# Tokens in runs of four per partition, epsilon on VectorE, and new issue lists in a graph-attention and expert kernel

### What does this kernel compute?

```python
def gnn(x, adj):                                  # 4 heads of 64
    q, k, v = (split_heads(x @ W) for W in (Wq, Wk, Wv))
    sim = einsum('bhid,bhjd->bhij', q, k) * 64 ** -0.5
    sim = where(adj[:, None], sim, -finfo.max)
    attn = softmax(sim, axis=-1)
    return merge_heads(einsum('bhij,bhjd->bhid', attn, v)) @ Wo + bo

def ffn(x):                                       # D = 256, 8 experts, hidden 1024
    n = layernorm(x, 1e-5) * ln_g + ln_b
    a = n @ attn_w.T + attn_b + x
    tok = a.reshape(2, 8, 512, 256)          # the token's place picks its expert
    h = gelu(tok @ fc1_w[e].T + fc1_b[e])
    y = h @ fc2_w[e].T + fc2_b[e]
    return gelu(y @ next_w.T + next_b)

x = x + gnn(layernorm(x), adj)
x = x + ffn(layernorm(x))
```

### What does the change do?

Token 4p + t now lies on partition p in row tile t, where it was token 128t + p, for x, the adjacency rows and the output. The keys come out of the transposes in the same new order, so the mask's columns are permuted as they are written: the mask is written in a row, and the adjacency bytes are read at a stride of four. The output stores still take one row tile each.

Epsilon is added to the variance on VectorE right behind the moments, where GpSimd did it, and for the second layer norm GpSimd takes two roots one after the other, each with its own semaphore, in place of one operation for both. The load of next_b is issued ahead of the square weights. All four lists are new. For GpSimd the whole list is shown, for VectorE its head; TensorE's and ScalarE's lists are left out here.

```diff
 DVE_ORDER = [
     ('stats1', 0, 0), ('stats1', 0, 1), ('normx', 0, 0), ('normx', 0, 1), ('wqkv', 0, 0), ('x', 0, 0),
-    ('wqkv', 0, 1), ('x', 0, 1), ('wqkv', 0, 2), ('stats1', 1, 0), ('k', 0, 0), ('q', 0, 0),
-    ('stats1', 1, 1), ('mask', 0, 0), ('mask', 0, 1), ('normx', 1, 0), ('normx', 1, 1), ('invert', 0, 0),
-    ('mask', 0, 2), ('mask', 0, 3), ('invert', 0, 1), ('q', 0, 1), ('invert', 0, 2), ('v', 0, 0),
-    ('mask', 0, 4), ('mask', 0, 5), ('split', 0, 0), ('invert', 0, 3), ('k', 0, 1), ('mask', 0, 6),
...
+    ('wqkv', 0, 1), ('x', 0, 1), ('stats1', 1, 0), ('k', 0, 0), ('q', 0, 0), ('normx', 1, 0),
+    ('wqkv', 0, 2), ('mask', 0, 0), ('mask', 0, 1), ('stats1', 1, 1), ('invert', 0, 0), ('mask', 0, 2),
+    ('mask', 0, 3), ('invert', 0, 1), ('q', 0, 1), ('invert', 0, 2), ('k', 0, 1), ('invert', 0, 3),
+    ('mask', 0, 4), ('mask', 0, 5), ('split', 0, 0), ('v', 0, 0), ('x', 1, 0), ('mask', 0, 6),
...
 POOL_ORDER = [
-    ('roots1', 0, 0), ('roots1', 0, 1), ('masks', 0, 0), ('roots1', 1, 0), ('roots1', 1, 1), ('divide', 0, 0),
-    ('fc1', 0, 0), ('divide', 0, 1), ('divide', 0, 2), ('fc1', 0, 1), ('fc1', 0, 2), ('divide', 0, 3),
-    ('divide', 0, 4), ('divide', 0, 5), ('divide', 0, 6), ('divide', 0, 7), ('masks', 1, 0), ('divide', 0, 8),
-    ('fc1', 0, 3), ('divide', 0, 9), ('xbo', 0, 0), ('divide', 0, 10), ('divide', 0, 11), ('divide', 0, 12),
-    ('divide', 0, 13), ('divide', 0, 14), ('fc2', 0, 0), ('fc2', 0, 1), ('divide', 0, 15), ('divide', 1, 0),
-    ('o', 0, 0), ('divide', 1, 1), ('fc2', 0, 2), ('divide', 1, 2), ('divide', 1, 3), ('wsq', 0, 0),
-    ('divide', 1, 4), ('o', 0, 1), ('divide', 1, 5), ('fc2', 0, 3), ('divide', 1, 6), ('divide', 1, 7),
-    ('divide', 1, 8), ('roots2', 0, 0), ('roots2', 0, 1), ('divide', 1, 9), ('xbo', 1, 0), ('divide', 1, 10),
-    ('divide', 1, 11), ('divide', 1, 12), ('wsq', 0, 2), ('divide', 1, 13), ('divide', 1, 14), ('divide', 1, 15),
-    ('o', 1, 0), ('o', 1, 1), ('roots2', 1, 0), ('roots2', 1, 1),
+    ('roots1', 0, 0), ('roots1', 0, 1), ('masks', 0, 0), ('roots1', 1, 0), ('divide', 0, 0), ('divide', 0, 1),
+    ('divide', 0, 2), ('roots1', 1, 1), ('fc1', 0, 0), ('divide', 0, 3), ('divide', 0, 4), ('divide', 0, 5),
+    ('divide', 0, 6), ('xbo', 0, 0), ('divide', 0, 7), ('divide', 0, 8), ('divide', 0, 9), ('divide', 0, 10),
+    ('divide', 0, 11), ('fc1', 0, 1), ('masks', 1, 0), ('divide', 0, 12), ('divide', 0, 13), ('divide', 0, 14),
+    ('wsq', 0, 0), ('divide', 0, 15), ('o', 0, 0), ('divide', 1, 0), ('divide', 1, 1), ('fc1', 0, 2),
+    ('fc1', 0, 3), ('divide', 1, 2), ('divide', 1, 3), ('divide', 1, 4), ('o', 0, 1), ('divide', 1, 5),
+    ('divide', 1, 6), ('roots2', 0, 0), ('divide', 1, 7), ('divide', 1, 8), ('roots2', 0, 1), ('divide', 1, 9),
+    ('divide', 1, 10), ('divide', 1, 11), ('divide', 1, 12), ('divide', 1, 13), ('fc2', 0, 0), ('divide', 1, 14),
+    ('divide', 1, 15), ('xbo', 1, 0), ('o', 1, 0), ('wsq', 0, 2), ('fc2', 0, 1), ('fc2', 0, 2),
+    ('o', 1, 1), ('fc2', 0, 3), ('roots2', 1, 0), ('roots2', 1, 1),
 ]
 
...
-        rstd_done = [sem(f"rstd_done{i}") for i in range(2)]
+        x_rstd_done, n_rstd_done, y_rstd_done = sem("x_rstd_done"), sem("n_rstd_done"), sem("y_rstd_done")
...
-            x_d = x.rearrange("b (t p) d -> b p t d", p=P)
-            adj_d = adj.rearrange("b (t p) k -> b p t k", p=P)
-            out_d = out.rearrange("b (t p) d -> b p t d", p=P)
+            x_d = x.rearrange("b (p t) d -> b p t d", t=QT)
+            adj_d = adj.rearrange("b (p t) k -> b p t k", t=QT)
+            out_d = out.rearrange("b (p t) d -> b p t d", t=QT)
...
             sp.dma_start(cols[:], columns).then_inc(cols_in, 16)
+            sp.dma_start(bnext_f32[:], b_next).then_inc(bnext_in, 16)
             sp.dma_start(w_raw_sq, w_sq.rearrange("w (c p) n -> p w c n", p=P)).then_inc(wsq_in, 16)
             sp.dma_start(bo_rows[:], b_o.partition_broadcast(P)).then_inc(bo_in, 16)
-            sp.dma_start(bnext_f32[:], b_next).then_inc(bnext_in, 16)
             sp.dma_start(adj_words[:, 1], adj_d[1]).then_inc(adj_in[1], 16)
...
                 for t in tiles:
                     last = V.bn_aggr(moments[:, 2 * b + which, t, :], stats[:, which, t, :])
                 last.then_inc(moments_done[which], 1)
+                tt = slice(HALF * u, HALF * (u + 1))
+                variance = moments[:, 2 * b + which, tt, 1]
+                wait_alone(dve, moments_done[which], at(2, b, u), dve_passed)
+                last = V.tensor_scalar(var_eps[:, 2 * b + which, 0, tt], variance, EPS, None, ALU.add)
+                if which == LN2:
+                    last = V.tensor_scalar(var_eps[:, 2 * b + which, 1, tt], variance, 1.0 + EPS, EPS * EPS, ALU.mult, ALU.add)
+                last.then_inc(eps_done[which], 1)
...
             def normalise_x(b, u):
-                dve.wait_ge(rstd_done[LN1], at(2, b, u))
+                dve.wait_ge(x_rstd_done, at(2, b, u))
...
             def normalise_y(b, u):
-                dve.wait_ge(rstd_done[LN2], at(2, b, u))
+                dve.wait_ge(y_rstd_done, at(2, b, u))
...
             def normalise_n(b, u):
 
 
-                dve.wait_ge(rstd_done[LN2], at(2, b, u))
+                dve.wait_ge(n_rstd_done, at(2, b, u))
...
-            def reciprocal_roots(b, u, which):
+            def reciprocal_root(b, u, which, part, done):
 
                 tt = slice(HALF * u, HALF * (u + 1))
-                wait_alone(pool, moments_done[which], at(2, b, u), pool_passed)
-                parts = 1 if which == LN1 else 2
-                last = G.tensor_scalar(var_eps[:, 2 * b + which, 0, tt], moments[:, 2 * b + which, tt, 1], EPS, None, ALU.add)
-                if which == LN2:
-                    last = G.tensor_scalar(var_eps[:, 2 * b + which, 1, tt], moments[:, 2 * b + which, tt, 1], 1.0 + EPS, EPS * EPS,
-                                           ALU.mult, ALU.add)
-                last.then_inc(eps_done[which], 1)
                 pool.wait_ge(eps_done[which], at(2, b, u))
-                G.tensor_tensor(rstd[:, 2 * b + which, 0:parts, tt], var_eps[:, 2 * b + which, 0:parts, tt], minus_half[:, 0:parts, tt],
-                                ALU.pow).then_inc(rstd_done[which], 1)
+                G.tensor_tensor(rstd[:, 2 * b + which, part, tt], var_eps[:, 2 * b + which, part, tt], minus_half[:, part, tt],
+                                ALU.pow).then_inc(done, 1)
 
             def x_roots(b, u):
-                reciprocal_roots(b, u, LN1)
+                reciprocal_root(b, u, LN1, 0, x_rstd_done)
 
             def x1_roots(b, u):
-                reciprocal_roots(b, u, LN2)
+                reciprocal_root(b, u, LN2, 1, n_rstd_done)
+                reciprocal_root(b, u, LN2, 0, y_rstd_done)
 
             def add_b_o(b, j):
                 if b == 0:
...
                 for t in range(QT):
-                    G.tensor_scalar(mask[:, b, t, :], adj_u8[:, b, t, :], -1.0, -MASKED, ALU.add,
+                    G.tensor_scalar(mask[:, b, t, :].rearrange("p (s k) -> p s k", s=QT),
+                                    adj_u8[:, b, t, :].rearrange("p (k s) -> p s k", s=QT), -1.0, -MASKED, ALU.add,
                                     ALU.mult).then_inc(mask_done, 1)
```

More of the change, by code:

```diff
@@ L38 @@
     ('xT', 0, 0), ('warm', 0, 0), ('warm', 0, 0), ('warm', 0, 0), ('xT', 0, 1), ('warm', 0, 0),
[L39 to L48, removed]
@@ L49 @@
-    ('nT', 0, 0), ('nT', 0, 1), ('turn', 1, 8), ('values', 1, 0), ('yT', 0, 0), ('yT', 0, 1),
-    ('attn', 0, 0), ('attn', 0, 1), ('scores', 1, 7), ('values', 1, 1), ('turn', 1, 9), ('turn', 1, 10),
+    ('warm', 0, 0), ('qk', 0, 0), ('qk', 0, 2), ('scores', 0, 0), ('qk', 0, 3), ('scores', 0, 1),
+    ('v', 0, 0), ('scores', 0, 2), ('turn', 0, 0), ('turn', 0, 1), ('xT', 1, 0), ('scores', 0, 3),
+    ('turn', 0, 2), ('v', 0, 1), ('scores', 0, 4), ('turn', 0, 3), ('xT', 1, 1), ('scores', 0, 5),
@@ new lines @@
+    ('turn', 0, 4), ('turn', 0, 5), ('qk', 1, 0), ('scores', 0, 6), ('turn', 0, 6), ('turn', 0, 7),
+    ('qk', 1, 1), ('values', 0, 0), ('scores', 0, 7), ('turn', 0, 8), ('turn', 0, 9), ('values', 0, 1),
+    ('scores', 1, 0), ('turn', 0, 10), ('qk', 1, 2), ('scores', 1, 1), ('turn', 0, 11), ('turn', 0, 12),
+    ('qk', 1, 3), ('turn', 0, 13), ('turn', 0, 14), ('scores', 1, 2), ('turn', 0, 15), ('values', 0, 2),
+    ('turn', 1, 0), ('scores', 1, 3), ('values', 0, 3), ('turn', 1, 1), ('scores', 1, 4), ('turn', 1, 2),
@@ L51 @@
+    ('v', 1, 0), ('scores', 1, 5), ('turn', 1, 3), ('turn', 1, 4), ('wo', 0, 0), ('turn', 1, 5),
+    ('wo', 0, 1), ('v', 1, 1), ('turn', 1, 6), ('shift', 0, 0), ('scores', 1, 6), ('turn', 1, 7),
+    ('values', 1, 0), ('nT', 0, 0), ('nT', 0, 1), ('scores', 1, 7), ('yT', 0, 0), ('turn', 1, 8),
+    ('yT', 0, 1), ('attn', 0, 0), ('attn', 0, 1), ('values', 1, 1), ('turn', 1, 9), ('turn', 1, 10),
     ('fc1', 0, 0), ('turn', 1, 11), ('turn', 1, 12), ('fc1', 0, 1), ('fc1', 0, 2), ('turn', 1, 13),
```

(53 more changed lines are left out.)

### Where does the old version spend its time?

The page is one execution under the profiler, slowest core; times in us unless marked ns, Lnnn a source line. Parts: engine busy times, 40 slices in busy tenths (PEclk is TensorE's granted clock), DMA queues, the critical chain, the costliest instruction groups (busy, mean ns, idle before and its releaser), DMA issues.

```text
span 151.3 us, 2439 instructions; the slowest of 8 cores (147.1 to 151.3 us)
## 1 busy us (share of the span) xinstructions
PE 142.3 (94%) x796; PEld 111.1 (73%) x796; DVE 103.6 (69%) x260; ACT 94.7 (63%) x190; POOL 64.8 (43%) x93
## 2 busy tenths in 40 slices
PE   6999983979999999998999999999999999999991
PEld 2477742847678676987777888889888888888891
DVE  1788974679999888999999655737863335532153
ACT  3063497298869968966499997792334498614331
POOL 2418419939977999797074633031600000000000
PEclk9999999699999999999999999999999999999999
DMA  4799830000080000000000000000000000000015
GB/s 140 196 270 214 212 121 0 0 0 0 4 256 25 0 0 2 4 0 0 0 0 4 0 0 0 0 2 4 2 0 0 0 0 4 0 0 0 35 41 202
DMA packets 6510, 6.58 MB, mean 44 GB/s; under 512 B 481, under 2 KB 6242, under 8 KB 6498
## 3 DMA queue, kind: packets, MB, share of 16 engines
q1 hardware_dynamic: 6498, 6.43, 15.2%
HBM read 5.38 MB, written 1.05 MB: 43 GB/s over the span
## 4 chain that ended last, share of the span: by engine, by line
PE 73%; DMA 11%; DVE 9%; issue 2%; POOL 2%; ACT 1%; SPq 1%; DVEq 0%
PE work_ps L422 26%; PE pT_ps L542 8%; PE score_ps L598 7%; PE pT_ps L598 7%; DMA w_raw<-in_w_fc 7%; PE score_ps L531 6%; PE o_ps L556 5%; PE o_ps L557 5%; DMA w_raw<-in_w_qkv 4%; PE work_ps L615 3%; PE work_ps L439 2%; DVE xT_lo L813 2%; PE work_ps L618 1%; DVE probs L898 1%; DVE wqkv_split L813 1%
## 5 line engine op out<-in xcount | busy, mean ns | idle before, releaser
L1044 POOL TENSOR_SCALAR probs<-probs,inv_total 128x512 f32<-128x512 f32 x32 | 21.9, 694 | 15.0 <-DVE inv_total L906 14.9
L695 ACT ACTIVATE probs<-probs,shift 128x512 f32<-128x512 f32 x32 | 22.9, 720 | 4.2 <-DVE shift L898 4.1
L813 DVE TENSOR_TENSOR pT_lo<-pT_ps,pT_hi 128x512 fp32r<-128x512 f32 x32 | 21.6, 681 | 4.7 <-ACT pT_hi L651 4.5
L898 DVE CUSTOM_DVE_ANT_0 probs<-score_ps,mask 128x512 f32<-128x512 f32 x32 | 21.2, 682 | 4.5 <-PE score_ps L531 4.2
L813 DVE TENSOR_TENSOR wqkv_split<-hid,qk 128x512 fp32r<-128x512 f32 x16 | 11.0, 688 | 16.4 <-ACT qk L651 16.3
L651 ACT ACTIVATE pT_hi<-pT_ps 128x512 fp32r<-128x512 f32 x32 | 18.4, 594 | 5.7 <-PE pT_ps L542 4.6
L542 PE MATMUL pT_ps<-ident,probs 128*128 128x128 f32 x128 | 18.8, 282 | 3.2 <-POOL probs L1044 2.6
L542 PEld LDWEIGHTS pT_ps<-ident,probs 128*128 128x128 f32 x128 | 14.6, 143 | 8.5 <-POOL probs L1044 4.6
L766 ACT ACTIVATE hid<-work_ps,cols 128x512 f32<-128x512 f32 x16 | 11.0, 685 | 10.9 <-PE work_ps L422 10.6
L531 PE MATMUL score_ps<-qk 64*128 64x512 f32 x96 | 16.0, 439 | 0.6 <-DVE shift L898 0.5
L556 PE MATMUL o_ps<-pT_hi,v_cat 128*128 128x512 f32 x32 | 13.3, 415 | 0.2 <-DVE o_f L927 0.2
(11 more groups left out here) (111 smaller groups left out, 329.6 us busy)
## 6 DMA issues: line engine op xcount, KB each, us to landing
w_raw<-in_w_fc SPq DMA_DIRECT2D x2, 1024.0 KB, 8.7
x_rows<-in_x SPq DMA_DIRECT2D x4, 256.0 KB, 5.3
w_raw<-in_w_qkv SPq DMA_DIRECT2D x3, 256.0 KB, 5.8
hid<-in_w_sq SPq DMA_DIRECT2D x1, 768.0 KB, 8.2
adj_words<-in_adj SPq DMA_DIRECT2D x2, 256.0 KB, 8.7
out<-mask SPq DMA_DIRECT2D x4, 128.0 KB, 1.7
out<-n_rows SPq DMA_DIRECT2D x4, 128.0 KB, 1.8
bo_rows<-in_b_o SPq DMA_DIRECT2D x1, 128.0 KB, 10.4
```

The lines of the kernel that those rows point to most:

```text
L695: A(probs[:, i, :], probs[:, i, :], ACT.Exp, bias=shift[:, i:i + 1], scale=-1.0, accum_out=total[:, i:i + 1]).then_inc(exp_done, 1)
L813: V.tensor_tensor(dst, src, f32(hi), ALU.subtract).then_inc(done, 1)
L898: V.tensor_tensor_reduce(out=probs[:, i, :], in0=score_ps[g % 2][:], in1=mask[:, b, t, :], scale=-SCALE, scalar=3.0e38, op0=ALU.add, op1=A ...
L1044: G.tensor_scalar(probs[:, i, :], probs[:, i, :], inv_total[:, i:i + 1], 1.0, ALU.mult, ALU.mult).then_inc(probs_done["pool"], 1)
```

### What were the times without the change?

| | before |
|---|---|
| median of 3 runs | 152.59 us |
| the profiled execution | 152.99 us |
| its span on the slowest core (core 5) | 151.3 us |
| spans of the eight cores | 147.1 to 151.3 us |
| TensorE matmul busy | 142.3 us (94%) |
| TensorE weight load busy | 111.1 us (73%) |
| VectorE busy | 103.6 us (69%) |
| ScalarE busy | 94.7 us (63%) |
| GpSimd busy | 64.8 us (43%) |
| DMA | 6510 packets, 6.58 MB |

### What was expected?

TensorE on the slowest of eight cores was taken as the bound, busy 142.3 of 151.3 us. Wait of 2.58 us plus 1.7 of clock made 4.3, of which 2.3 was counted, giving 150.3 us (148.6 to 152.3).

### Did it help?

New time over old: 0.9883, so faster.

The kernel after took 150.77 us, the median of 4 runs (150.06 to 151.56), beside 152.86 us for the kernel before; the ratio is 0.9883, with a 95% interval of 0.9835 to 0.9932. It is faster by 1.2%.

What follows compares the result with a forecast made beforehand.

Steps and rivals of the forecast that it cites:

- The main cause: Head of GpSimd's list: three divisions ahead of the first fc1 split remove 2.58 us of idle TensorE on the slowest core.
- 1.7 us was counted for the clock of the slowest: TensorE from 23 to 40 us: the lowered granted clock after the idle time goes, worth 1.7 us.
- Not all of it comes back: Discount on the 4.3 us: clean cores still reach about 149, new lists can place other waits; 2.3 us counted.
- fewer, larger packets should land a little sooner: Loads of x and adjacency: longer runs in memory make transfers land a little sooner; no separate size in the sum.
- the small additions on VectorE: Small additions on VectorE, with the moved splits: mostly in idle time, counted as nothing.
- The rival, a slow strided mask: VectorE's four masks, 2.65 us, double at stride four; scores some 2.6 us later, time about 153.8; chance of slower 0.13.

### Why the prediction held, and where it missed

The forecast was 150.3 us (148.6 to 152.3), faster; measured were 150.77 us, a ratio of 0.9883 (0.9835 to 0.9932) to the kernel before. The time is right, but one of its steps was mis-sized and one was wrong. That the total came so close was in part luck: a discount taken for other reasons was about as large as what the wrong step left out.

**The main cause** is the one named. In the kernel before, GpSimd's list put the first fc1 weight split between the first and the second division of the softmax. The split waited up to 3.41 us for the weights to land, and TensorE stood 2.58 us behind the divisions on the slowest core, then ran at a lowered clock (0.84 and 0.92 in the next two stretches). With only the head of that list changed (the second and third division ahead of the first split, and divisions between the first three splits), the kernel took 150.9 us beside 152.8. With only the split put back behind the first division in the kernel after, it took 155.6 us: on one core TensorE idled 2.93 us, and its granted clock was then 0.50 for 4 us. That is worse than the kernel before, because the fc1 load is issued later there (16.16 us against 11.37). On the kernel before, the span of each core followed the start of the split one for one. The rows of core 2 and then of core 4:

```profile
19.58 0.61 POOL L1060 CAST fc_hi<-w_raw 128x512 fp32r<-128x512 f32 x1 [0.33 <-DMA w_raw<-in_w_fc]
```

```profile
21.60 0.61 POOL L1060 CAST fc_hi<-w_raw 128x512 fp32r<-128x512 f32 x1 [2.62 <-DMA w_raw<-in_w_fc]
...
24.30 0.65 PE L542 MATMUL pT_ps<-ident,probs 128*128 128x128 f32 x4 [2.45 <-POOL probs L1044]
```

Their spans are 147.1 and 149.1 us. On all six cores that kept their clock the span is the start of the split plus 127.5 us, to a tenth. The two whose clock fell took 1.4 and 1.5 us more than that (the split at 21.66 and 22.27 us, spans of 150.6 and 151.3), where 1.7 us was counted for the clock of the slowest. The metric is the slowest of eight such cores.

**"Not all of it comes back": right in size, wrong in its reason.** 4.3 us were counted on the slowest core (2.58 of wait and 1.7 of clock) and 2.3 taken; 2.1 came (152.86 to 150.77). The first reason given was that clean cores stay near 149 us. But the two at 149.0 and 149.1 us had only kept their clock: their TensorE had idled 2.42 and 2.45 us at the same place, so 149 was no floor. The second was that the new lists may place other waits. Other waits came, but not by the lists: the whole change without epsilon on VectorE took 148.9 us, 3.5 below the 152.4 of the kernel before beside it, with a median core of 146.7. What held the gain back was the addition of epsilon on VectorE.

**Step mis-sized: the layout, "fewer, larger packets should land a little sooner", entered at nothing.** With the layout alone the kernel took 149.5 us (ratio 0.9765, 0.9706 to 0.9825). In the first 24 us there were 3026 packets in place of 4306, and fc1 landed after a median of 7.3 us in place of 9.6, so that even the old list waited 1.10 us at most. That cure is not a firm one. With the layout and epsilon on VectorE, on the old lists, fc1 landed on one core only after 10.6 us, TensorE idled 1.94 us, and the core took 151.4. In the kernel after the split waits on no core. The layout and the list cure the same wait: the whole change without the layout took 150.7 us, the same as with it, and that is why this error did not show in the time. How far they add with epsilon on GpSimd stays open. There the list's head alone took 150.9 us, and the layout with all new lists 148.9; but the first has a loss of its own, 1.0 us of idle TensorE between 30 and 50 us, where the second has 0.2, and the new lists on the old layout with epsilon on GpSimd were not run. The page "DMA: Bandwidth & Descriptors" of the Trainium skill (section "Why small descriptors are slow (HBM only)") gives a fixed overhead of about 3 cycles per packet of 32-byte beats. By it, 2 KB in four packets cost 76 cycles against 67 in one, 12% less; for the 0.5 MB of adjacency, at the 270 GB/s of the busiest early slice in the profile of the kernel before, that is an estimate of 0.23 us. For the 1 MB of x, whose packets went from 1 to 2 KB, it is 70 cycles against 67 and an estimate of 0.17 us, 0.40 together. The traces agree with its direction and not with its size: the packets' time fell by 1.4 us and the landing by 2.3. What makes up the rest was not isolated.

**Step that failed: "the small additions on VectorE ... lie mostly in idle time and I count nothing for them".** With the additions returned to GpSimd and the two roots of the second layer norm joined again, and all else of the change kept, the kernel took 148.89 us. So the additions cost 1.5 us of span on the median core (148.2 against 146.7), and in time from 1.1 us (by the ratios 0.9883 and 0.9813, whose intervals overlap) to 1.9 (by the medians). No run separates the roots from the additions, but the traces put the loss on the additions: TensorE never waits for the roots, and VectorE waits less for them apart (0.26 us in the second batch, where it waits 1.20 for the joint one). The additions themselves are 0.17 us each. What costs is where they stand. VectorE has to wait for its own moments before it adds, at two places where TensorE waits for what VectorE does next: the masking near 18 us (0.69 us of idle TensorE), and, behind the second layer norm's moments near 67 us, the low part of the second batch's values, for which TensorE waits 0.77 us at 69.10. On the old lists the same additions, again with the roots apart, took the layout's 149.4 us to 151.0.

The second wait may also cost clock. In two of the four runs of the kernel after one core had a mean clock of 0.989, and in none of the six runs without the additions was a core below 0.995. The profiled execution of the kernel after has no such core, but those of two kernels with the same wait have one each: with the layout undone one core's clock fell to 0.50 right behind 0.77 us of this wait, and with one statistics step moved later on VectorE one core's was 0.70 from 68 to 72 us, behind 0.76 us of it. Still, two of the four runs with only GpSimd's list changed had such a core too, with no addition on VectorE, so this cause stays open.

The page "VectorE: DVE Perf Modes" of the Trainium skill (section "The DRAIN you can't avoid") says that a read of an earlier result on the same engine is not safe without a semaphore or an instruction between. By that rule the wait can't simply be dropped; no run here tried it. The traces show what stands around it: 0.14 us from the end of the moments (17.76 + 0.25) to the addition at 18.15, and 0.51 us put down to "issue" ahead of the next masking, which is absent when the addition is on GpSimd. What VectorE does in those 0.51 us is not shown.

**The rival, a slow strided mask, did not come.** The four masks of a batch, read at a stride of four, took 2.69 us on core 5, where they took 2.65. The scores were indeed delayed near 18 us, but by the addition, not by the masks.

**The new lists** taken together: with the layout and with epsilon on GpSimd, the kernel took 149.4 us on the old lists and 148.9 on the new ones; the ratios to before (0.9765 and 0.9813) don't tell them apart, and the median cores took 147.15 and 146.7. Their main worth in this change is that they make it independent of when fc1 lands, and that lies in one place of GpSimd's list: with its head alone changed, TensorE is busy 5.97 us or more of the six from 20 to 26 us on all eight cores, whenever fc1 lands.

### What carries over to other kernels?

Keep work that waits for a late transfer out of the front of an in-order list that a faster engine feeds on, and judge it by the slowest core, since the landing of one load differed by 3.3 us between the cores of one run. When a change has several parts that cure the same wait, run each alone: here either cure alone gave about the whole gain or more, and a third part took 1.1 to 1.9 us of it back behind a right total. A tiny operation that reads its own engine's last result is priced by the wait around it and by who stands behind it, not by its 0.17 us.
